# Second modulation stage in item 0, third normalisation in two halves, one sum behind a normalisation

### What is the reference?

```
attn_in  = LN(x; ln1) * (1 + cond @ g1 + g1_b) + cond @ b1 + b1_b
x = attention(attn_in, attn_in, rotary) + x
cross_in = LN(x; ln1) * (...) + ...                  # same modulation
x = attention(cross_in, LN(context), rotary) + x
ffn_in   = LN(x; ln2) * (1 + cond @ g2 + g2_b) + cond @ b2 + b2_b
x = gelu(ffn_in @ w1 + b1) @ w2 + b2 + x
# second layer: mod = silu(c) @ W_ada + b_ada, split in six; three blocks as above
```

### What was edited?

The second modulation stage moves from item 15 to item 0. With it go the load of its weights (512 KB in two parts at items 8 and 9, now one load behind the third of the first weights and ahead of the first swap), the small silu chain on VectorE (item 8 to item 0), and `context_aggregate(0)`, which moves ahead of the rotated sum. The third norm of the first half is aggregated at the end of item 26 and no longer in item 27; GpSimd's power for it moves ahead of the sine of item 28; its first two sequences are normalised where the aggregate was. In item 30 the rotated sum of item 31 now follows `normalise(30)`.

```diff
@@ sync
-                elif s <= 9:
-                    part = slice((4 * s - 30) * P, (4 * s - 26) * P)
-                    load(wmod[:, part], wmod_in[:, part], ld_mod[1])
-                elif s <= 17:
+                elif 10 <= s <= 17:
                     load(wqkv[:, s - 2, :], wqkv_in[:, s - 2, :], ld_wqkv[s - 2])
...
             load(wqkv[:, 2, :], wqkv_in[:, 2, :], ld_wqkv[2])
+            load(wmod[:, 2 * P:], wmod_in[:, 2 * P:], ld_mod[1])
             swap(1)
@@ gpsimd, l0_slot
                     normalise_second(s - 1)
+                if s == 27:
+                    inv_std(0, 2)
                 if 0 <= s < ITEMS - 2:
                     pool.wait_ge(scores[0], s + 1)
@@ gpsimd, background0
-                if s == 27:
-                    inv_std(0, 2)
@@ vector, l0_slot
                 shift0(s)
-                if s == 30:
-                    rope_sum(31)
                 normalise(s)
-                if s < 30:
+                if s == 0:
+                    silu_condition()
+                    context_aggregate(0)
+                if s < 31:
                     rope_sum(s + 1)
@@ vector, middle0
                 if s == 27:
-                    ln_aggregate(2, 0)
+                    ln_normalise(2, 0, 0, 2)
@@ vector, background0
-                if s in (0, 1):
-                    context_aggregate(s)
+                if s == 0:
+                    modulation(1, O)
+                if s == 1:
+                    context_aggregate(1)
...
                 if s == 8:
-                    silu_condition()
...
-                if s == 15:
-                    modulation(1, O)
                 if s == 26:
                     ln_stats(2, 0)
+                    ln_aggregate(2, 0)
                 if s == 27:
-                    ln_normalise(2, 0)
+                    ln_normalise(2, 0, 2, HALF)
@@ tensor
-                pe.wait_ge(ld_mod[stage], 16 * (stage + 1))
+                pe.wait_ge(ld_mod[stage], 16)
...
-                if s == 14:
+                if s == 0:
                     pe.wait_ge(mod_read, 2)
...
                 transpose_probs(s, 0)
+                if s == 0:
+                    pe.wait_ge(silu_done, 1)
+                    modulation(1, O)
                 if 1 <= s < 30:
                     prob_values(s - 1)
...
-                if s == 15:
-                    pe.wait_ge(silu_done, 1)
-                    modulation(1, O)
```

More of the change, by code:

```diff
@@ L238, in loads @@
                     load(wsq[:, part], wsq_in[:, part], ld_sq)
-                elif s <= 9:
-                    part = slice((4 * s - 30) * P, (4 * s - 26) * P)
-                    load(wmod[:, part], wmod_in[:, part], ld_mod[1])
-                elif s <= 17:
+                elif 10 <= s <= 17:
                     load(wqkv[:, s - 2, :], wqkv_in[:, s - 2, :], ld_wqkv[s - 2])
-                elif s <= 21:
+                elif 18 <= s <= 21:
                     part = slice((s - 18) * BANK, (s - 17) * BANK)
```

### What does the profiler show before the change?

One profiled execution on the slowest core, in us unless ns is written; L12 is line 12 of the kernel. 1 busy time (PEld: TensorE's weight loads), 2 busy tenths in 40 slices (PEclk: granted clock), 3 DMA queues, 4 the chain that ended last, 5 costly groups with the idle time before them and its releaser, 6 DMA issues.

```text
span 397.4 us, 9852 instructions
## 1 busy us (share of the span) xinstructions
PE 377.9 (95%) x3597; PEld 284.2 (72%) x3597; DVE 304.4 (77%) x655; ACT 294.5 (74%) x1023; POOL 171.1 (43%) x155
## 2 busy tenths in 40 slices
PE   7989999999999999999999898998999999999987
PEld 3557777776778777777777567775777778788665
DVE  4978998977888777988787758673658978888741
ACT  2377877877868778878787785779679787987932
POOL 4376544445555454554545334340365550302120
PEclk9999999999999999999999999999999999999999
DMA  7133333322333332332211200000000000000001
GB/s 231 54 123 120 107 126 107 120 101 103 125 115 107 106 106 87 129 123 84 81 68 67 82 27 28 2 2 1 2 2 2 2 3 2 2 3 2 2 0 53
DMA packets 17474, 25.90 MB, mean 65 GB/s; under 512 B 3631, under 2 KB 6194, under 8 KB 17426
## 3 DMA queue, kind: packets, MB, share of 16 engines
q1 hardware_dynamic: 17106, 25.05, 18.7%
q10 hardware_dynamic: 288, 0.22, 0.3%
q0 software_dynamic: 32, 0.00, 0.0%
HBM read 8.48 MB, written 0.52 MB: 23 GB/s over the span
## 4 chain that ended last, share of the span: by engine, by line
PE 61%; DVE 18%; ACT 10%; issue 6%; POOL 3%; DMA 1%; SPq 0%; DVEq 0%; POOLq 0%
PE bank L983 49%; PE bank L1069 7%; ACT prob L451 4%; PE bank L1279 4%; DVE nmax L859 3%; DVE xn L671 3%; ACT raw L537 2%; DVE prob L740 2%; DVE nmax L729 2%; DVE qk L771 2%; POOL xn L290 1%; DVE hT L682 1%; DVE qk L761 1%; DVE probT L754 1%; DVE st L656 1%
## 5 line engine op out<-in xcount | busy, mean ns | idle before, releaser
L309 POOL TENSOR_TENSOR swp<-swp,small 128x512 f32<-128x512 f32 x62 | 78.8, 1280 | 53.6 <-PE bank L983 31.7
L451 ACT ACTIVATE prob<-bank,nmax 128x128 f32<-128x128 f32 x256 | 91.5, 391 | 2.2 <-DVE nmax L729 2.2
L537 ACT ACTIVATE raw<-bank,nmax 128x128 f32<-128x128 f32 x256 | 72.9, 390 | 11.6 <-DVE nmax L859 11.3
L729 DVE TENSOR_REDUCE nmax<-bank 128x4 f32<-128x512 f32 x64 | 41.2, 686 | 33.0 <-PE bank L983 33.0
L451 ACT ACTIVATION_READ_ACCUMULATOR prob<-bank,nmax 128x1 f32 x256 | 59.3, 231 | 0.0
L355 POOL TENSOR_TENSOR prob<-prob,rz 128x512 f32<-128x512 f32 x29 | 30.2, 1042 | 58.0 <-DVE rz L734 58.0
L859 DVE TENSOR_REDUCE nmax<-bank 128x4 f32<-128x512 f32 x64 | 41.2, 685 | 17.1 <-PE bank L983 17.1
L983 PE MATMUL bank<-hT,wqkv 128*128 128x512 f32 x96 | 49.1, 595 | 0.2 <-DVE qk L761 0.2
L283 POOL TENSOR_TENSOR rstd<-vare,neg_half 128x4 f32<-128x4 f32 x12 | 12.3, 1024 | 84.1 <-DVE vare L663 84.0
L1069 PEld LDWEIGHTS bank<-small,prob 128*128 128x128 f32 x256 | 28.4, 140 | 24.3 <-DVE prob L740 13.4
L457 ACT ACTIVATE probT<-bank 128x512 f32<-128x512 f32 x32 | 19.1, 597 | 35.1 <-PE bank L1069 35.1
(11 more groups left out here) (114 smaller groups left out, 661.3 us busy)
## 6 DMA issues: line engine op xcount, KB each, us to landing
swp<-raw SPq DMA_DIRECT2D x124, 128.0 KB, 2.1
wqkv<-in_wqkv SPq DMA_DIRECT2D x16, 256.0 KB, 2.8
wff<-in_wff SPq DMA_DIRECT2D x4, 256.0 KB, 3.1
x<-in_x SPq DMA_DIRECT2D x2, 256.0 KB, 4.6
wmod<-in_wmod SPq DMA_DIRECT2D x2, 256.0 KB, 2.7
ctx<-in_ctx SPq DMA_DIRECT2D x1, 384.0 KB, 6.6
ctxT<-in_ctxT SPq DMA_DIRECT2D x1, 384.0 KB, 3.5
wsq<-in_wsq SPq DMA_DIRECT2D x1, 320.0 KB, 2.9
```

Source lines behind the costliest of these rows:

```text
L309: nc.gpsimd.tensor_tensor(four(swp[:, m % 2, f, :]), four(swp[:, m % 2, f, :]), sin[f], ALU.mult).then_inc(rope_sin[f], 1)
L451: last = nc.scalar.activation(prob[:, hh, bcols(u)], S[hh][:, bcols(u)], ACT.Exp, bias=nmax[:, s % 2, hh, u:u + 1], accum_out=zsum[:, s % ...
L537: last = nc.scalar.activation(prob1[:, s % 2, hh, bcols(u)], score_bank(s, hh)[:, bcols(u)], ACT.Exp, bias=nmax[:, s % 2, hh, u:u + 1])
L729: nc.vector.tensor_reduce(nmax[:, s % 2, hh, :], four(S[hh][:, :]), AX.X, ALU.max, negate=True).then_inc(rowmax[hh], 1)
```

### What were the times without the change?

| | |
|---|---|
| time, median of three runs | 400.03 us |
| the profiled execution's own time | 399.18 us |
| its span in the trace | 397.4 us |
| TensorE matmuls busy | 377.9 us, 95% |
| VectorE busy | 304.4 us, 77% |
| ScalarE busy | 294.5 us, 74% |
| GpSimd busy | 171.1 us, 43% |
| granted TensorE clock | 9 or more tenths in all 40 slices |
| chain of work that ended last | PE 61%, DVE 18%, ACT 10%, issue 6%, POOL 3% |
| DMA's busy share, 12 to 16 us | 0.00 |
| VectorE's four operations of the second modulation | start 130.21 us, end 131.40 us |

### What happened to the run time?

Change in run time: -0.49%.

| | before | changed |
|---|---|---|
| median | 400.18 us (19 runs, 398.45 to 402.92) | 398.36 us (19 runs, 397.65 to 398.81) |
| ratio | | 0.9951, 95% interval 0.9939 to 0.9962 |
| the profiled execution: time, span | 399.18, 397.4 us | 398.38, 396.5 us |

The kernel became 1.8 us faster in the medians, 1.96 us by the ratio (400.18 x 0.0049). The two traces differ by 0.9 us in the span: the traced execution before is 1.0 us quicker than its median, the traced one after lies on its median.

A forecast was written before the change was run, and what follows sets the result against it. The prediction took TensorE, busy 95% of the span, to set the pace. Item 15 gave -1.8, item 0 cost +0.5, the third norm gave -0.5: -1.8 us, from 400.0 to 398.2 us, range 397.0 to 399.6.

The forecast's parts named there:

- Item 15 gives 1.8 us: In item 15, the 16 small modulation matmuls and the restart behind them leave TensorE's path: 1.8 us saved.
- Item 0 takes 0.5 us: In item 0, added matmuls outlast TensorE's wait and four VectorE operations push item 1's row maximum; 0.5 us charged.
- the silu chain and the context aggregate fit into VectorE's wait: In item 0, both, about 1.3 us together, fit where VectorE waited 1.33 us for GpSimd before the rotated sum.
- Items 27 and 28 give 0.5 us: With the third norm's work moved, the maximum at 220.11 should start at about 219.5: 0.5 us gained.
- the aggregate, put at its own 0.6 us: About 0.6 us of VectorE work moves from item 27 to item 26, where VectorE idles 2 us.
- the early half: Half the normalisation moves ahead of item 27's softmax; item 28's score comes 0.65 us later, still just ahead of VectorE.
- Item 30 gives nil within 0.2 us: In item 30, swapping sum and normalisation starts one sooner and delays the other: nil within 0.2 us.
- The load arrives in time and delays nothing: The modulation weights for item 0 arrive in time, as no DMA runs between 12 and 16 us; no cost charged.
- rival of early items held up by some 2.5 us: Load and longer item 0 delay early items 2.5 us, early half normalisation item 27 0.65 us: 401.4 us; slower 0.04.

### Why the total came out as predicted, and two of its terms did not

The main cause of the measured 1.8 us: the second modulation stage leaves item 15, which gives 1.80 us (8.44 to 6.64 us), but it costs items 0 and 1 about as much, and what remains is the third norm, whose aggregate moved into an idle time of VectorE (1.0 us in items 27 and 28). With the modulation moved alone the kernel stood at ratio 1.000 (0.9982 to 1.0019), with the third norm's part alone at 0.9972 (0.9954 to 0.9991), with all of it at 0.9951 (0.9939 to 0.9962). The two parts alone add up to 1.1 us of the 1.96 us by the ratio; the other 0.8 us lies within their intervals and no run says where it comes from.

The forecast was 398.2 us and 398.36 us was measured, but its sum was -1.8 + 0.5 - 0.5. By the medians the stage in item 0 cost about 1.3 us more than its term, and the third norm gave 0.5 us more than its own, so that the total came this close is in part luck.

- **Item 15 gives 1.8 us.** Right: 1.80 us in the trace, and 1.79 us with the modulation moved alone.
- **Item 0 takes 0.5 us.** Wrong, and the largest miss. The scores of items 0 to 2 are 16.46 us apart for 13.83 us before, 2.63 us more. The step that failed is "the silu chain and the context aggregate fit into VectorE's wait". VectorE waited there for GpSimd's sines (products of 128x512), and while one of them runs, a VectorE operation with two inputs in SBUF, or one of the small ones of the chain, doesn't finish: the normalisation took 1.70 us for 0.69 us, and the first silu operation 1.23 us for the 0.16 us that it takes with GpSimd idle, both to the end of a sine. So an idle time of VectorE that GpSimd fills was not free for this work. With the chain moved ahead of the items, the kernel took 397.20 us for 398.36 us, and item 0 fell from 9.05 to 7.71 us, of which about 1.0 us is the chain's and the rest goes with a sine that came earlier: this part is shown. The other 1.3 us of items 0 and 1 are not taken apart; candidates are the matmuls' own length, TensorE's lower clock, and a first sine that starts later. By the Trainium skill, "SBUF — State Buffer", section "SBUF: two separate sides", GpSimd shares a port pair with those VectorE operations that have two inputs in SBUF or run in a two-port mode, and it is "an exclusive lock, not a bandwidth split", held by whichever starts first for its whole instruction. The traces agree for GpSimd's operations of 512 columns: a normalisation that they held up ended 0.54 to 0.56 us behind the sine. They do not for its power on 4 columns, beside which the same normalisation, with both inputs in SBUF, took its plain 0.69 us and ended first. The measurement decides here, as far as GpSimd's spans are exact; GpSimd and VectorE in the changed kernel:

```profile
37.43 1.00 POOL L294 TENSOR_TENSOR rstd_c<-vare_c,neg_half 128x4 f32<-128x4 f32 x1
37.48 0.69 DVE L738 TENSOR_TENSOR prob<-prob,rz 128x512 f32<-128x512 f32 x1
```

- **The cost of items 0 and 1 in the medians** is less than in the traces: with the modulation moved alone, item 15's 1.8 us and the ratio of 1.000 leave about 1.8 us (0.9982 to 1.0019, so 1.1 to 2.6 us). The executions with the old item 0 scatter more (398.45 to 402.92 us before, 397.65 to 398.81 us changed), and in three traces of kernels with the old item 0 the stretch from item 0's scores to item 9's took 63.4, 64.3 and 65.9 us in executions of 397.39, 399.18 and 400.62 us. From the first to the second it is a normalisation that meets a late sine in items 5 and 7 (1.0 us). From the second to the third it is items 5 and 7 again (0.4 us) and, in item 1, a late sine that the rotated sum waits for (0.9 us). Items 5 and 7 are 1.05 us shorter in the changed kernel's trace than in the one before, and this is no work of the change, since the kernel with the third norm's part alone has the same 6.64 us there. Of the five traces with the stage in item 0 one has such a meeting at its full cost (7.33 us in item 7) and one a short one (6.81 us), of the three without it two have it; why was not tried.
- **Items 27 and 28 give 0.5 us.** The direction was right and the size too small: 0.99 us (18.20 for 19.19 us). The mis-sized term is the aggregate, put at its own 0.6 us. Without it the round of item 27 runs 0.45 us earlier, and the last of four normalising operations, which had lasted 1.39 us against a sine of GpSimd, comes ahead of that sine and lasts 0.33 us. With the aggregate moved and the normalisation left in one piece the stretch took 17.70 us, so the aggregate's move is worth 1.5 us, and the early half, which was put at 0.65 us in item 27 that VectorE would not wait for, costs 0.5 us: it holds up the copy and the softmax of item 27, and through them the next scores, for which VectorE now waits 0.18 us. That kernel took 397.68 us, 0.7 us below the changed one's median but only 0.1 us by the ratios.
- **Item 30 gives nil within 0.2 us.** Right, and for the reason given, that one step starts sooner and the other later: the scores of item 31 come 0.27 us sooner (5.91 for 6.18 us) and the transposes behind them 0.36 us later (1.45 for 1.09 us), which makes 0.1 us lost. It was not run by itself, but each of the eight traces has one of the two orders and agrees with the others of its order within 0.1 us.
- **The load arrives in time and delays nothing.** Right: with the load moved alone the ratio was 1.0002 (0.998 to 1.0025). The rival of early items held up by some 2.5 us named the load; the trace has a cost of that size in items 0 and 1, but not from the load.

What stays open: in all five traces with the modulation in item 0, the first sine starts 3.3 to 3.7 us behind the first scores, in the three others 2.7 us, because its transfer lands later (median 2.3 to 2.5 us for 2.0 to 2.1 us). The load is not the reason. In the same stretch those five have one packet of an instruction queue and the others none, but whether it delays the transfer was not tried. What TensorE's lower clock costs is known only where it falls early: in the trace of the modulation moved alone it fell ahead of item 1's scores, VectorE waited 1.03 us for them, and items 0 and 1 took 18.02 us; in the other three traces where it fell, it fell behind or within these scores, and they took 16.1 to 16.5 us.

### What carries over to other kernels?

An idle time of VectorE is a place for more work only if GpSimd's large operations are not in it; look at both engines' rows in the same window, and compare an operation's length there with its length elsewhere. Small chains whose inputs are there early, like the silu here, belong ahead of the steady rounds (1.0 to 1.2 us for three small operations). When the terms of a change are checked one by one and not only the total, one finds parts that cost: here the split normalisation, with 0.5 us in the traces. A time from item to item must be followed to the end of the span, as what one item gains the next can give back. The changed kernel with both the early chain and the normalisation in one piece was not run.

### What did the runs show of the hardware that was not expected?

TensorE's granted clock fell from 1.00 to 0.50 (2.4 to 1.2 GHz) in item 1 of the changed kernel, behind the 16 matmuls of 8 columns. The matmul rows leave TensorE busy 0.94 of the 2 us from 22 to 24 us and 1.85 of the 2 us from 24 to 26 us. Windows view of the changed kernel:

```profile
24.00:26.00 2.00, 1.85 (x16) 1.00 0.41 147
26.00:28.00 2.00, 2.00 (x22) 0.89 0.19 70
28.00:31.00 3.00, 3.00 (x10) 0.51 0.30 87
31.00:33.00 2.00, 2.00 (x18) 1.00 0.21 75
```

In this stretch a pair of matmuls of 128x512 took 1.92 us for 1.02 us. Sixteen of 19 executions of the changed kernel have a mean clock of 0.991 to 0.996 over the span, and one of 49 executions of the kernel before (0.996; the others 0.999 and 1.000). The same 16 matmuls at item 15 before did not lower it. Filling the wait of 0.93 us ahead of them with four matmuls of 512 columns did not keep it up (0.50 from 26 to 29 us). With the silu chain early, three of six executions have a mean clock of 0.996.

The three changed executions with a mean clock of 0.999 or 1.000 took 398.61, 398.77 and 398.77 us, no less than the others, so here a mean clock of 0.996 seems to cost little that another wait in item 1 doesn't cost as well: in the trace with the silu chain early the clock stayed at 1.00 and item 1 still took 7.37 us, with TensorE waiting 1.07 us for a normalisation. A mean clock of 0.991 goes with longer times: the one changed execution with it took 398.81 us, the longest of the 19, and with the modulation moved alone the three with it took 400.41 to 401.23 us, the other nine 399.05 to 400.07 us.
